# Record scatters split between the placing stage and the third layer; the third layer's update projected by columns and transposed

## The edit

The record scatters of a group are split. Two of the four are issued by POOL in the placing stage, ahead of the group's `h1` scatters; the other two stay in the third layer, at a later place. The third layer's update is made with features as rows (three products of 512 columns and one for the bias, by the helper `typed`), copied by ScalarE to a new SBUF tile, and turned back on TensorE by four transposes. The places of most steps of the third layer move on POOL, DVE, ACT, PE and SP.

```diff
+            def scatter_first(g):
+                need(pool, Q["pos"], 2 * g)
+                landed(pool, rec_scat, g - 2)
+                pool.sem_inc(pool_turn, 1)
+                for t in range(g * T, g * T + T // 2):
+                    pool.indirect_dma_start(out=rec, ...).then_inc(rec_scat.sem(g), 16)
-            sweep(NGE, [(1, 0, scatter_h1)])
+            sweep(NGE, [(1, 0, scatter_first), (1, 0.435, scatter_h1)])
...
             def scatter_rec(g):
                 need(pool, Q["pos"], 2 * g + 1)
-                landed(pool, rec_scat, g - 2)
+                landed(pool, rec_scat, NGE - 2 + g % 2)
+                landed(pool, rec_late, g - 2)
-                for t in range(g * T, (g + 1) * T):
+                for t in range(g * T + T // 2, (g + 1) * T):
...
-            sweep(NGE, [(1, 0, gather_src2), (1, 0.074, gather_dst2), (1, 0.548, scatter_rec), (1, 5.24, scatter_x3)])
+            sweep(NGE, [(1, 0, gather_src2), (1, 0.196, gather_dst2), (1, 4.222, scatter_rec), (1, 5.645, scatter_x3)])
...
             def l2_sum(g):
-                need(dve, E2["u"], g)
+                need(dve, E2["uturn"], g)
...
+            def l2_update_out(g):
+                need(act, E2["u"], g)
+                need(act, E2["uturn"], g - 1)
+                copy(flat(uC), bank[:, 6, :], E2["uout"])
...
             def l2_update(g):
                 need(pe, E2["gm"], g)
                 need(pe, E2["var3"], g - 1)
-                for t in range(T):
-                    c = slice(t * P, (t + 1) * P)
-                    for k in range(K):
-                        nc.tensor.matmul(bank[:, 6, c], gm[:, k, c], Wu[:, k, :], start=(k == 0), stop=False)
-                    last = nc.tensor.matmul(bank[:, 6, c], ohT[:, g % 3, 1, c], tparts[:, 3, :], start=False, stop=True)
-                last.then_inc(E2["u"].sem, 1)
+                typed(6, Wu, 3, gm, ohT[:, g % 3, 1, :], E2["u"])
+
+            def update_turn(g):
+                need(pe, E2["uout"], g)
+                transposes(bank[:, 6, :], uC, E2["uturn"])
-            sweep(NGE, [(1, 0, turn_s), (1, 0.059, turn_d), (1, 0.605, l2_key), (1, 0.738, l2_query),
-                        (1, 0.742, relate_k), (1, 0.768, l2_value), (1, 0.867, l2_att), (1, 1.272, relate_v),
-                        (1, 1.341, spread_a), (1, 1.598, spread_c), (1, 2.249, l2_update), (1, 2.55, l2_affine)])
+            sweep(NGE, [(1, 0, turn_s), (1, 0.106, turn_d), (1, 0.732, l2_key), (1, 0.784, l2_value),
+                        (1, 0.898, l2_query), (1, 0.92, relate_k), (1, 1.093, l2_att), (1, 1.187, relate_v),
+                        (1, 1.298, spread_a), (1, 1.399, spread_c), (1, 2.27, l2_update), (1, 2.563, l2_affine),
+                        (1, 2.752, update_turn)])
```

More of the change, by code:

```diff
@@ L241, in gnn @@
         den_in = view([P, 1]); agg_in = view([P, 1]); den = view([P, 2, G]); dg = view([P, G]); rd = view([P, G])
-        aS = view([P, G]); vA = view([P, G]); agg2 = view([P, 2, G]); nrm = view([P, G]); gm = view([P, K, G])
+        aS = view([P, G]); vA = view([P, G]); agg2 = view([P, 2, G]); nrm = view([P, G]); gm = view([P, K, G]); uC = view([P, T, P])
         o2 = view([P, T, D]); y2 = view([P, T, D]); gain = view([P, 2, T, D]); row2 = view([P, 2, T, 2 * D])
@@ L271, in gnn @@
         x_in, h1_out, x2n_out = ring("x_in", 6, 1), ring("h1_out", 3, 2), ring("x2n_out", 4, 1)
-        keys_in, h1_back, h1_scat, rec_scat = ring("keys_in", 3, 1), ring("h1_back", 3, 1), ring("h1_scat", 3, T), ring("rec_scat", 2, T)
+        keys_in, h1_back, h1_scat, rec_scat = ring("keys_in", 3, 1), ring("h1_back", 3, 1), ring("h1_scat", 3, T), ring("rec_scat", 2, T // 2)
         x2_in, h2_out = ring("x2_in", 3, 2), ring("h2_out", 2, 4)
@@ L285, in gnn @@
         E2.update(zip("g gm u ubg ubgc var3 sd3".split(), (old.again(NGN) for old in B2.values())))
-        E2["twice"] = Signal(sem("e2_twice"))
+        E2["twice"] = Signal(sem("e2_twice")); E2["uout"] = Signal(sem("e2_uout")); E2["uturn"] = Signal(sem("e2_uturn"))
         E2.update(zip("ln3 y row cs cd ck cv".split(), (E1[n].again(NGE) for n in ("t", "td", "tdc", "agg", "u", "uc", "z"))))
@@ L289, in gnn @@
         gate_2, type_in, x3_scat = keys_in.again(NGE, 2), ring("type_in", 3, 4), src0.again(NGE, T)
+        rec_late = rec_scat.again(NGE, T // 2)
         four = 16 * T
@@ L333, in third_done @@
         def third_done(eng):
-            all_landed(eng, rec_scat, NGE)
+            all_landed(eng, rec_late, NGE)
             all_landed(eng, x3_scat, NGE)
@@ L501, in load_x2e @@
                 sp.dma_start(x2r[:, g % 3], rows(x2e, g)).then_inc(x2_back.sem(g), 16)
-            sweep(NGE, [(1, 0, load_gate2), (1, 1.621, load_types), (1, 2.335, load_x2e)])
+            sweep(NGE, [(1, 0, load_gate2), (1, 0.699, load_types), (1, 3.418, load_x2e)])
             sp.wait_ge(Q["sent"].sem, 32)
@@ L571, in scatter_h1 @@
                 scatter(h1, sidx[:, g, :], h1r[:, g % 3], h1_scat.sem(g))
-            sweep(NGE, [(1, 0, scatter_h1)])
+            def scatter_first(g):
[3 more added lines that the diff above has]
+                for t in range(g * T, g * T + T // 2):
+                    pool.indirect_dma_start(out=rec, out_offset=bass.IndirectOffsetOnAxis(ap=posi[:, t:t + 1], axis=0),
+                                            in_=ends[:, t, :], in_offset=None).then_inc(rec_scat.sem(g), 16)
+            sweep(NGE, [(1, 0, scatter_first), (1, 0.435, scatter_h1)])
             def gathers1(g):
@@ L609, in scatter_rec @@
                 need(pool, Q["pos"], 2 * g + 1)
-                landed(pool, rec_scat, g - 2)
+                landed(pool, rec_scat, NGE - 2 + g % 2)
+                landed(pool, rec_late, g - 2)
                 pool.sem_inc(pool_turn, 1)
-                for t in range(g * T, (g + 1) * T):
+                for t in range(g * T + T // 2, (g + 1) * T):
                     pool.indirect_dma_start(out=rec, out_offset=bass.IndirectOffsetOnAxis(ap=posi[:, t:t + 1], axis=0),
-                                            in_=ends[:, t, :], in_offset=None).then_inc(rec_scat.sem(g), 16)
-            sweep(NGE, [(1, 0, gather_src2), (1, 0.074, gather_dst2), (1, 0.548, scatter_rec), (1, 5.24, scatter_x3)])
+                                            in_=ends[:, t, :], in_offset=None).then_inc(rec_late.sem(g), 16)
+            sweep(NGE, [(1, 0, gather_src2), (1, 0.196, gather_dst2), (1, 4.222, scatter_rec), (1, 5.645, scatter_x3)])
             third_done(pool)
@@ L1020, in _ @@
             dve.wait_ge(weights, 3)
[L1021 to L1024, removed]
+            sweep(NGE, [(1, 0, l2_mask_src), (1, 0.127, l2_mask_dst), (1, 0.324, l2_mask_k), (1, 0.372, l2_mask_v),
+                        (1, 0.405, l2_prod), (1, 0.817, l2_max), (1, 1.148, l2_va), (1, 1.184, l2_den),
+                        (1, 1.203, l2_agg), (1, 1.253, l2_rden), (1, 1.361, l2_divide), (1, 1.655, l2_mask_upd),
+                        (1, 2.368, l2_sum), (1, 2.815, l2_shift3), (1, 2.878, l2_rows)])
             third_done(dve)
@@ L1297, in l2_copy_v @@
                 copy(vm[:, 0, :], bank[:, 3, :], E2["cv"])
[L1298 to L1301, removed]
+            sweep(NGE, [(1, 0, l2_copy_s), (1, 0.25, l2_copy_d), (1, 0.598, l2_copy_k), (1, 0.649, l2_query),
+                        (1, 0.759, l2_copy_v), (1, 1.293, l2_exp), (1, 1.309, l2_weights), (1, 1.536, l2_guard),
+                        (1, 1.82, l2_gelu), (1, 2.364, l2_update_out), (1, 2.371, l2_gain), (1, 2.932, l2_std3),
+                        (1, 3.261, l2_norm3), (1, 3.508, l2_twice)])
             third_done(act)
```

## The program it belongs to

```python
alpha = att_exp / (denom[edge_dst] + 1e-16)
aggr = segment_sum(alpha[:, :, None] * msg, edge_dst, n).reshape(n, HID)
h_new = _typed_proj(gelu(aggr), W_upd, b_upd, node_type)   # sum over 3 types of where(type == k, x @ W[k] + b[k], 0)
out = h_new + x
out = (out - mean(out)) * rsqrt(var(out) + LN_EPS)
out = out * ln_gamma[node_type] + ln_beta[node_type]
```

## Baseline

| what | value |
|---|---|
| time, median of 3 (lowest to highest) | 3607.2 us (3604.14 to 3609.36) |
| profiled execution: own time, span | 3614.07 us, 3612.3 us |
| busy, share of the span | PE 78%, DVE 82%, ACT 57%, POOL 69% |
| record scatters, 196 in all | 208.3 us busy, 59.8 us idle before them, of it 59.5 "issue" |
| `h1` scatters, first and last start | about 694 us, 1057.31 us |
| record scatters, first and last start | 1635.9 us, 2730.0 us |

### One profiled run, no edit

The page is one execution under the profiler, slowest core; times in us unless marked ns, Lnnn a source line. Parts: engine busy times, 40 slices in busy tenths (PEclk is TensorE's granted clock), DMA queues, the critical chain, the costliest instruction groups (busy, mean ns, idle before and its releaser), DMA issues. The chain is left out here.

```text
span 3612.3 us, 52770 instructions
## 1 busy us (share of the span) xinstructions
PE 2815.2 (78%) x11920; PEld 1620.4 (45%) x11920; DVE 2973.7 (82%) x10375; ACT 2048.4 (57%) x4359; POOL 2506.3 (69%) x2378
## 2 busy tenths in 40 slices
PE   6888888655558888878999999999996556565564
PEld 3566666222225555543444444444443333333332
DVE  8899998999988999987999899998997555555554
ACT  4677777555545555553555555555554555555553
POOL 7666664444456777767777777777774777777775
PEclk8999999888889999989999999999998566666665
DMA  6777776787878999993232333333331212212221
GB/s 186 241 239 246 239 250 221 237 279 262 270 266 277 330 328 336 337 294 105 87 93 88 93 98 100 102 102 102 102 103 51 47 47 47 47 47 48 47 47 32
DMA packets 486330, 584.60 MB, mean 162 GB/s; under 512 B 153659, under 2 KB 261555, under 8 KB 486019
## 3 DMA queue, kind: packets, MB, share of 16 engines
q1 hardware_dynamic: 407619, 444.78, 38.6%
q0 software_dynamic: 78400, 136.45, 12.3%
HBM read 339.55 MB, written 259.65 MB: 166 GB/s over the span
## 5 line engine op out<-in xcount | busy, mean ns | idle before, releaser
L541 POOL DMA_INDIRECT arena<-mem_h,idx x588 | 672.2, 1143 | 204.0 <-issue 177.4
L1142 ACT ACTIVATE arena<-bank 128x512 f32<-128x512 f32 (+3 forms) x686 | 382.6, 577 | 534.2 <-PE bank L1576 157.8
L547 POOL DMA_INDIRECT mem_h<-arena,sidx x392 | 401.6, 1025 | 343.3 <-DMA arena<-mem_h1e 172.9
L541 POOL DMA_INDIRECT arena<-in_xt,idx x392 | 398.7, 1017 | 191.4 <-issue 116.0
L1357 PE MATMUL bank<-ident,arena 128*128 128x128 f32 x1764 | 315.9, 314 | 240.1 <-ACT arena L1312 203.0
L541 POOL DMA_INDIRECT arena<-out_x,arena x392 | 394.4, 1006 | 125.1 <-issue 123.3
L1357 PEld LDWEIGHTS bank<-ident,arena 128*128 128x128 f32 x1764 | 235.1, 161 | 404.4 <-ACT arena L1312 236.3
L1367 PE MATMUL bank<-W,arena 128*128 128x128 f32 x1960 | 404.4, 319 | 0.0
L1367 PEld LDWEIGHTS bank<-W,arena 128*128 128x128 f32 x1960 | 315.6, 219 | 51.0 <-issue 50.3
L911 DVE SCALAR_TENSOR_TENSOR arena<-arena 128x512 f32<-128x512 f32 (+1 forms) x490 | 310.2, 681 | 22.1 <-ACT arena L1142 19.6
L547 POOL DMA_INDIRECT out_x<-arena,sidx x196 | 215.8, 1101 | 96.5 <-issue 58.2
(11 more groups left out here) (238 smaller groups left out, 7090.6 us busy)
## 6 DMA issues: line engine op xcount, KB each, us to landing
mem_h<-arena SPq DMA_DIRECT2D x196, 256.0 KB, 5.4
arena<-mem_x2n SPq DMA_DIRECT2D x196, 256.0 KB, 4.4
out_x<-arena SPq DMA_DIRECT2D x196, 256.0 KB
arena<-mem_gates SPq DMA_DIRECT2D x147, 256.0 KB
arena<-in_x SPq DMA_DIRECT2D x98, 256.0 KB
mem_x2n<-arena SPq DMA_DIRECT2D x98, 256.0 KB
arena<-mem_h1e SPq DMA_DIRECT2D x98, 256.0 KB, 4.5
mem_h2n<-arena SPq DMA_DIRECT2D x98, 256.0 KB
```

The costliest lines, as they stand in the source:

```text
L541: pool.indirect_dma_start(out=dst[:, t, :], out_offset=None, in_=table, in_offset=bass.IndirectOffsetOnAxis(ap=index[:, t:t + 1], axis=0), ...
L547: pool.indirect_dma_start(out=table, out_offset=bass.IndirectOffsetOnAxis(ap=index[:, t:t + 1], axis=0), in_=src[:, t, :], in_offset=None, ...
L1142: nc.scalar.activation(dst, src, func, **kw).then_inc(done.sem, 1)
```

## A guess before measuring

The prediction took POOL and TensorE as full in the third layer, with TensorE the bound after the change. It summed 3607 - 34 (third layer) + 4 (placing) = 3577 us, 8 times in 10 between 3552 and 3604.

## Timing with the edit

Change in run time: -1.6%.

The kernel after takes 3553.55 us (median of 4 runs, 3552.69 to 3556.93), the kernel before 3608.28 us (4 runs). The ratio is 0.9843, 95% interval 0.9828 to 0.9858: 54.7 us less. The profiled run of after took 3552.91 us, with a span of 3550.9 us.

A forecast was written before the change was run, and what follows sets the result against it.

The forecast's parts named there:

- The bound: Third layer: POOL (GpSimd) never waits for data; losing two record scatters, 2.7 us a group, it falls to 20.4 us and TensorE becomes the bound.
- TensorE's work: Third layer: 22.6 us a group falls to about 22.1 us; 22.4 us with waits, saving 34 us over 49 groups.
- The 0.3 us for leftover waits: Third layer, TensorE: the longer update (product, ScalarE copy, transposes, sum) leaves some waits, so 22.4 us is taken, not 22.1 us.
- The update: Third layer, TensorE: update of 4.09 us becomes a 3.09 us typed product plus 0.55 us of transposes, 0.45 us less.
- Placing: Placing stage: two more scatters, 2.7 us a group, fit POOL's 3.9 us wait; 4 us charged for late scatters and stage end.
- the feared stall of the loads behind late scatters: Placing: row buffers come free late, SP's queue stalls loads; half of 2.7 us a group adds 66 us, 3639 us; slower 0.11.

## Afterwards

### Why the direction was right and the gain too small

The main cause of the measured gain: in the old order GpSimd's 16 indirect DMAs a group took longer than TensorE's work on it, and two fewer made TensorE the pace. With the split of the records alone, no step reordered and the update left as it was, the time fell to 0.9891 of the kernel before (0.9872 to 0.9910), 34 us between the medians, and a third-layer group from a mean of 23.00 us to a steady 22.19 us, TensorE busy all the time. In the profiled runs that made the layer 38 us shorter (1103.8 to 1065.7 us), and it began 6 us later. The update by columns adds the rest: with the split and old orders kept, it took a group from 22.19 to 21.63 us and the ratio to 0.9835 (0.9819 to 0.9851).

*The bound.* The prediction said that GpSimd was full in the third layer, since it waited for nothing but its 0.30 us issue gaps. Right for the kernel before. With the split undone in the changed kernel, GpSimd again had no wait for data, VectorE again waited for its stores, and the time rose to 0.9922. Two things were missing. GpSimd starts the layer with a lead, and in that kernel 24 steps still ran at 21.78 us before it was used up. And 16 DMAs are not 23 us in every order: with the new orders alone, neither the split nor the columns, GpSimd kept up with groups of 22.44 us, its gathers a steady 57 to 61 us ahead of the key product, and VectorE waited for no store; the time, 0.9985, was held there by TensorE.

*TensorE's work.* This step failed. The prediction took TensorE's busy time a group, 22.6 us, as its work, took 0.45 us off for the update, added 0.3 us for waits that would be left, and came to 22.4 us. The changed kernel takes 21.78 us in steady state (21.80 us as a mean over the layer), so the third layer gained 57.5 us (1103.8 to 1046.3 us between the first and the last key product), not 34 us. The term that was mis-sized most is the work in the old form: it was 22.19 us, not 22.6 us, since busy time also counts what products take longer at the lower clock, and that was part of what was to go away. By the trace's granted clock it cost some 12 us of the 800 us that the 22.6 us was read from, about 0.3 us a group. In one group of the kernel before, the update waited 1.91 us and then two of its four tiles took 1.65 us for 0.94 us, with the clock at 0.68 there (start, length, line, idle before it):

```profile
1923.77 0.94 PE L1600 MATMUL bank<-Wu,arena 128*128 128x128 f32 x6 [1.91 <-DVE arena L911]
...
1924.80 1.65 PE L1600 MATMUL bank<-Wu,arena 128*128 128x128 f32 x6
...
1926.59 1.65 PE L1600 MATMUL bank<-Wu,arena 128*128 128x128 f32 x6
```

Two score products 22.19 us apart, with no wait between them, stood in the same trace. The 0.3 us for leftover waits, a guess, was about right: 0.35 us is left, for VectorE's product ahead of the score. From measured parts, the sum is 22.19 - 0.56 (columns, in the old order) - 0.20 (new order) + 0.35 (wait) = 21.78 us.

*The update.* 4.09 us against 3.64 us was predicted; 3.39 us (2.90 and 0.49) was measured in the changed kernel, and 3.53 us with the old orders. The length of a step was read from a place with other neighbours. A small error, and in the safe direction.

*Placing.* The prediction charged 4 us for two more scatters a group there, and the third layer began 4.0 us later; that agreement is luck. In the three profiled kernels without the split the layer began at 1639.5 to 1647.0 us, in the five with it at 1638.2 to 1648.4 us, so by then no cost of the split stands out. In the stage itself the `h1` scatters ran from 636.6 to 1057.3 us before (the table ahead, with about 694 us, has the start of a later group) and from 642.0 to 1064.0 us after: they start 5 us later, behind the first records, and take 422 us for 421 us. GpSimd took up the 2.6 us out of a wait of 3.9 us. In the changed kernel it goes from group to group like this (start, length, line, idle before it):

```profile
936.27 0.97 POOL L579 DMA_INDIRECT mem_rec<-ends,posi  x1 [1.91 <-DVE posi L824]
937.55 0.97 POOL L579 DMA_INDIRECT mem_rec<-ends,posi  x1 [0.31 <-issue]
938.82 1.00 POOL L548 DMA_INDIRECT mem_h<-arena,sidx  x1 [0.30 <-issue]
...
942.79 0.98 POOL L548 DMA_INDIRECT mem_h<-arena,sidx  x1 [0.31 <-issue]
944.91 0.97 POOL L579 DMA_INDIRECT mem_rec<-ends,posi  x1 [1.13 <-DVE posi L824]
```

In these groups it waits for VectorE's places and for nothing else, and the feared stall of the loads behind late scatters did not come; 1.1 to 1.9 us of idle time are left here. A record scatter holds GpSimd for 0.97 us, though it moves 1 KB. The Trainium skill, Perfetto Trace Analysis, section DMA Instruction — SWDGE (GPSIMD), says that such a span ends when the descriptors are written and not when the data has moved; the trace agrees, since a gather of 64 KB holds GpSimd for hardly longer, 1.01 us in the median.

*The new orders.* The prediction gave them no price, and that was right by luck. With the new orders and the split but the update by rows, the time was 0.9992 of before: TensorE's clock fell to its lower level in the key product of two groups in seven, which cost 1.69 us each, and the other groups took 0.25 us more. With the columns that fall of the clock was gone too. So the worth of the update by columns depends on the order beside it: by the ratios, 54 us with the new orders (0.9992 to 0.9843) and 20 us with the old (0.9891 to 0.9835). The same holds for the split: under the new orders it brought 28 us by the ratios with the update by columns (0.9922 to 0.9843), and nothing with the update by rows (0.9985 to 0.9992).

### What to carry to other kernels

An engine whose only idle time in a stage is its issue gap may be the pace there; its lead and the engines behind it tell. Where GpSimd paced, the lead of its gathers had shrunk (33 to 40 us from a group's first gather to its key product in the kernel before, 57 us in the kernel after) and VectorE waited for its stores. With the split and the columns in the old order GpSimd showed no other idle time either, one gather of each group holding it for some 3 us where the others take 1.0 to 1.6 us, but its lead stayed at 51 to 52 us and TensorE, without a wait, set the pace. Where it is the pace, its instructions are worth moving to a stage where the same engine waits, as here, where 2.6 us a group fitted into a wait of 3.9 us. When the pace passes to another engine, take that engine's work from a group that waited for nothing, start to start, not from its busy time over a stretch with waits in it. And price an order of steps together with the form of the steps: one order cost 33 us with the update by rows and nothing with the update by columns.

### What the runs showed of the hardware

TensorE's clock fell without a wait. In the kernel with the split, the new orders, the update by rows and the score product moved back, TensorE was busy for all of 1800 to 2500 us, and yet the granted clock went to 0.62 over 4.5 us in the key product of 13 of 48 steps, each time behind the same run: the 16 update products of 128 columns, then products with 8 or 9 rows of weights. The run stands ahead of the other key products too, and there the clock held, so it is not enough by itself. In the kernel with the split alone, whose order is the old one, the 512-column products of the second relation stand between that run's halves; its clock stayed at 1.00, and TensorE was as busy. The Trainium skill, TensorE: Matmul & The Clock Gate, section Part 1: The HAM clock gate (the "warmup" mystery), has two clock levels, 1.2 and 2.4 GHz, and an activity of the engine that decides between them; its examples of a fall are idle gaps. Here a fall came with no gap in the records. Which property of those small products counts was not tried, and stays open.
